# One transformer layer on one core: where the second batch's layer norm sits in the first head pair

**Trace summary.** One profiled execution on the slowest core, in us unless ns is written; L12 is line 12 of the kernel. 1 busy time (PEld: TensorE's weight loads), 2 busy tenths in 40 slices (PEclk: granted clock), 3 DMA queues, 4 the chain that ended last, 5 costly groups with the idle time before them and its releaser, 6 DMA issues.

```text
span 488.2 us, 11517 instructions
## 1 busy us (share of the span) xinstructions
PE 476.9 (98%) x3902; PEld 411.6 (84%) x3902; DVE 419.5 (86%) x708; ACT 362.2 (74%) x688; POOL 304.1 (62%) x363
## 2 busy tenths in 40 slices
PE   8999999999999999999999999999999999999896
PEld 8865788888988898888788998899888988889786
DVE  6569989989998898889988999889988999978556
ACT  1468787887788778877888688878887788684463
POOL 2223797888668866884468857885688656754100
PEclk9999999999999999999999999999999999999899
DMA  6500029432943295362622592349234933000003
GB/s 224 232 1 0 1 45 216 98 87 59 201 97 86 49 199 109 87 137 47 130 62 70 104 203 52 87 94 203 59 86 84 202 70 87 1 1 3 3 3 89
DMA packets 29485, 44.80 MB, mean 92 GB/s; under 512 B 3200, under 2 KB 21120, under 8 KB 29184
## 3 DMA queue, kind: packets, MB, share of 16 engines
q1 hardware_dynamic: 28896, 43.96, 38.8%
q10 hardware_dynamic: 544, 0.26, 0.2%
HBM read 6.46 MB, written 1.05 MB: 15 GB/s over the span
## 4 chain that ended last, share of the span: by engine, by line
PE 87%; DVE 8%; POOL 2%; ACT 2%; issue 1%; DVEq 0%; POOLq 0%; ACTq 0%
PE ps L741 24%; PE ps L725 21%; PE ps L707 11%; PE ps L708 11%; PE ps L639 5%; PE ps L788 3%; PE ps L634 2%; PE ps L933 2%; PE ps L911 2%; DVE neg_max L1491 1%; DVE pt_lo L1475 1%; PE ps L900 1%; PE ps L645 1%; PE ps L596 1%; POOL x L481 1%
## 5 line engine op out<-in xcount | busy, mean ns | idle before, releaser
L1475 DVE TENSOR_TENSOR pt_lo<-ps,pt_hi 128x512 fp32r<-128x512 f32 x256 | 163.5, 680 | 1.6 <-ACT pt_hi L1125 1.6
L1491 DVE TENSOR_REDUCE neg_max<-ps 128x1 f32<-128x1024 f32 x128 | 156.6, 1223 | 9.2 <-PE ps L712 5.4
L1125 ACT ACTIVATE pt_hi<-ps 128x512 fp32r<-128x512 f32 x256 | 138.9, 596 | 31.2 <-PE ps L725 31.1
L454 POOL TENSOR_SCALAR probs<-probs,inv_sum 128x1024 f32<-128x1024 f32 x128 | 144.6, 1130 | 26.7 <-POOL inv_sum L451 26.7
L741 PE MATMUL ps<-pt_hi,v_slot 128*128 128x256 f32 x512 | 149.9, 324 | 0.0
L1145 ACT ACTIVATE probs<-ps,neg_max 128x1024 f32<-128x1024 f32 x128 | 142.4, 1113 | 6.6 <-DVE neg_max L1491 4.8
L725 PE MATMUL ps<-ident,probs 128*128 128x128 f32 x1024 | 133.1, 273 | 0.6 <-DVE pt_lo L1475 0.5
L725 PEld LDWEIGHTS ps<-ident,probs 128*128 128x128 f32 x1024 | 117.0, 140 | 14.6 <-POOL probs L454 0.7
L741 PE MATMUL ps<-pt_lo,v_slot 128*128 128x256 f32 x512 | 127.7, 282 | 0.0
L451 POOL TENSOR_TENSOR inv_sum<-row_sum,powers 128x1 f32<-128x1 f32 x128 | 70.7, 552 | 88.5 <-ACT probs L1145 88.5
L741 PEld LDWEIGHTS ps<-pt_hi,v_slot 128*128 128x128 f32 x512 | 96.8, 189 | 9.6 <-issue 9.6
(11 more groups left out here) (149 smaller groups left out, 411.2 us busy)
## 6 DMA issues: line engine op xcount, KB each, us to landing
q_st<-arena SPq DMA_DIRECT2D x28, 256.0 KB, 3.7
k_hi<-arena SPq DMA_DIRECT2D x28, 256.0 KB, 5.1
k_lo<-arena SPq DMA_DIRECT2D x28, 256.0 KB, 5.3
v_slot<-v_all SPq DMA_DIRECT2D x14, 512.0 KB, 4.7
arena<-arena SPq DMA_DIRECT2D x28, 256.0 KB, 5.4
f_sb<-in_f SPq DMA_DIRECT2D x2, 1024.0 KB, 10.1
x<-in_tok SPq DMA_DIRECT2D x2, 512.0 KB, 7.4
w_slot<-in_w_pairs SPq DMA_DIRECT2D x8, 128.0 KB, 2.0
```

The lines of the kernel that those rows point to most:

```text
L454: pool.tensor_scalar(probs[:, t % 4, :], probs[:, t % 4, :], inv_sum[:, t % 4:t % 4 + 1], 1.0, ALU.mult, ALU.mult).then_inc(norm_done, 1)
L1125: act.activation(dst, ps[:, transposes_bank(t, a, drain), :].rearrange("p (j c) -> p j c", c=P), ACT.Copy).then_inc(hi_done, 1)
L1475: dve.tensor_tensor(pt_lo[at], ps[:, transposes_bank(t, a, drain), :].rearrange("p (j c) -> p j c", c=P), pt_hi[at].bitcast(F32), ALU.subt ...
L1491: dve.tensor_reduce(neg_max[:, t % 4:t % 4 + 1], ps[:, SCORES + 2 * (t % 2):SCORES + 2 * (t % 2) + 2, :].rearrange("p a c -> p (a c)"), AX ...
```

**Old kernel.**

| | before |
|---|---|
| time, median of 3 | 490.02 us |
| profiled execution: time, span | 490.05 us, 488.2 us |
| TensorE busy | 476.9 us (98%) |
| VectorE busy | 419.5 us (86%) |
| ScalarE busy | 362.2 us (74%) |
| GpSimd busy | 304.1 us (62%) |
| chain that ended last | TensorE 87%, VectorE 8%, GpSimd 2%, ScalarE 2% |
| granted TensorE clock, mean | 0.997 |

**Computes.**

```python
# x: token ids (2, 1024); D = 128, 8 heads of 64, 16 experts, groups of 16 tokens
h = relu(causal_depthwise_conv(fake_quant(emb)[x]))
y = layernorm(h)
q, k, v = split(y @ Wqkv.T)                       # Wqkv spectrally normalised
dots = (q @ k.T) * exp(temperature); dots[diagonal] = -max
h = h + softmax(dots) @ v @ Wo.T + b_out
z = layernorm(h)                                  # then the expert layer, by groups of 16 tokens
h = h + expert_ffn(z)
```

**Patch.** The second batch's statistics move from steps 2 to 5 (two tiles each) to steps 6 and 7 (four tiles each), the variances from step 6 to 7, and normalising from steps 9 to 12 (two tiles each) to steps 8 and 9 (four tiles each). On GpSimd, in the first pair, the split of a projection comes behind the row of its step instead of ahead of it, and the root for the second batch comes in step 7 (behind the row, ahead of the split) instead of step 6. The second batch's bias is added in the fourth pair's step 13 instead of the first pair's step 15. The last pair's layer norm is left as it was.

```diff
--- before.py
+++ after.py
@@ -446,7 +446,8 @@
             def divide(pair):
                 for k in range(2):
                     for t in range(SPH):
-                        split_qk(pair, k, t)
+                        if pair.i > 0:
+                            split_qk(pair, k, t)
                         wait_apart(pool, exp_done, pair.step0 + k * SPH + t + 1)
                         pool.tensor_tensor(inv_sum[:, t % 4:t % 4 + 1], row_sum[:, t % 4:t % 4 + 1],
                                            powers[:, 3 * NT:3 * NT + 1], ALU.pow).then_inc(recip_done, 1)
@@ -455,8 +456,10 @@
                                            1.0, ALU.mult, ALU.mult).then_inc(norm_done, 1)
                         if (k, t) == (0, 0) and pair.i == 0:
                             output_root()
-                        if (k, t) == (0, 6) and pair.i == 0:
-                            deviations(2)
+                        if pair.i == 0:
+                            if (k, t) == (0, 7):
+                                deviations(2)
+                            split_qk(pair, k, t)
                         if (k, t) == (0, 6) and pair.i == 7:
                             deviations(3)
                         if k == 1 and t < 2 and pair.i > 0:
@@ -469,7 +472,7 @@
                         if (k, t) == (1, 5) and pair.i == 0:
                             pool.wait_ge(attn_loaded, 32)
                             add_bias(0)
-                        if (k, t) == (1, 7) and pair.i == 0:
+                        if (k, t) == (1, 5) and pair.i == 3:
                             add_bias(1)
 
             run_pairs(pool, divide)
@@ -1419,23 +1422,33 @@
                                       group_max[rows, first:end].unsqueeze(2).broadcast_to(
                                           [ES, end - first, GROUP]), ALU.is_equal).then_inc(choose, 1)
 
-            def spread_norm(b, first, k, t):
+            def next_norm(k, t):
+
+                if k == 0 and t >= 6:
+                    if t == 6:
+                        dve.wait_ge(h_ready, 4)
+                    for i in range(4 * (t - 6), 4 * (t - 5)):
+                        tile_statistics(NT + i)
+                    if t == 7:
+                        variances(2)
+                elif k == 1 and t < 2:
+                    if t == 0:
+                        dve.wait_ge(rstd_done, 3)
+                    for i in range(4 * t, 4 * t + 4):
+                        normalise_tile(NT + i, x_hat[1][:, i, :], xhat_done)
+
+            def last_norm(k, t):
 
                 if k == 0 and 2 <= t < 6:
-                    if t == 2 and first:
-                        dve.wait_ge(h_ready, 4)
                     for i in (2 * (t - 2), 2 * (t - 2) + 1):
-                        tile_statistics(b * NT + i)
+                        tile_statistics(i)
                 elif k == 0 and t == 6:
-                    variances(2 if first else 3)
+                    variances(3)
                 elif k == 1 and 1 <= t < 5:
                     if t == 1:
-                        dve.wait_ge(rstd_done, 3 if first else 4)
+                        dve.wait_ge(rstd_done, 4)
                     for i in (2 * (t - 1), 2 * (t - 1) + 1):
-                        if first:
-                            normalise_tile(b * NT + i, x_hat[1][:, i, :], xhat_done)
-                        else:
-                            normalise_tile(b * NT + i, x2[:, b * NT + i, :], x2_done)
+                        normalise_tile(i, x2[:, i, :], x2_done)
 
             def add_output(first, bank):
 
@@ -1511,11 +1524,11 @@
                         if (k, t) == (1, 7) and pair.i in (0, 4):
                             dve.wait_ge(bias_added, 1 + pair.i // 4)
                         if pair.i == 0:
-                            spread_norm(1, True, k, t)
+                            next_norm(k, t)
                         elif pair.i == 7:
                             if k == 0 and t == 0:
                                 dve.wait_ge(work_read, pair.uses)
-                            spread_norm(0, False, k, t)
+                            last_norm(k, t)
 
             run_pairs(dve, pair_steps)
             drain = Pair(8)
```

**Effect.** The kernel needs nearly the same time, 0.31% more.

The changed kernel took 491.13 us (median of 9 runs, 490.73 to 492.18) against 489.44 us for the kernel before on the same chip (median of 9, 489.23 to 490.89): ratio 1.0031, 95% interval 1.002 to 1.0042. It is slower by about 1.6 us (the medians differ by 1.69 us).

A forecast was written before the change was run, and what follows sets the result against it. VectorE binds the first pair twice, TensorE everything behind; gains of 0.8 and 0.75 us are more than given back at steps 10 and 11. Sum +1.6 us at most, taken as +1.3: 491.3 us, range 489.2 to 492.6.

The forecast's parts named there:

- The early gain: First pair, 41 to 49 us: moving the second batch's statistics to steps 6 and 7 brings TensorE forward about 0.8 us.
- The late root: First pair, step 7: GpSimd's root for the second batch ends at about 63.1 us, where VectorE wants it at 61.6.
- The price of a pack: Steps 8 and 9: four normalised tiles take about 2.4 us, making VectorE's step 4.7 us against 3.69 us.
- The sum: Step 14 begins at about 79.6 us instead of 78.0; +1.6 us at most, taken as +1.3 for tiles finding GpSimd idle.
- The way to the other side: Normalising at nearer 0.3 us a tile, root in time, keeps VectorE within a step: 488.6 us; over 0.2% faster given 0.13.
- the two gains: About 0.8 us from moving the statistics early, and some 0.75 us no longer lost at step 13.
- The order of split and row: GpSimd, first pair: splits end 3 us later, at 73 us; the loads they release still land before the second pair.
- The bias in the fourth pair: Fourth pair: 2.4 us of GpSimd work, off the path.

The follow-up runs named there:

- the first four variants: Changed kernel with root ahead of row 7 (490.38 us), normalising at two tiles a step (489.98), splits ahead of rows (491.93), root first with one-column subtractions (487.89).

**Why the prediction was right.**

It gave 491.3 us, a range of 489.2 to 492.6 and slower as the likeliest; measured were 491.13 us against 489.44 us, with a ratio of 1.0031 (1.002 to 1.0042). That the two times lie 0.17 us apart is partly luck: the forecast added 1.3 us to the 490.02 us known for the kernel before, which took 0.58 us less this time, and the change cost 1.69 us. It is the size of the change, its direction and the places of the waits that came true.

**The main cause.** Four tiles normalised in each of two consecutive steps (two packs of four) do not fit. VectorE needs 2.33 us in a step for the maximum and the low halves; with four tiles it needs 4.7 us (2.33 + 2.37) where TensorE has 3.69 us of work, and VectorE starts the first pack 1.52 us late besides, for want of the root. It runs behind, TensorE's transposes wait for its low half twice (1.65 and 1.23 us, against one wait of 0.55 us before), and TensorE is the bound of everything after. With two tiles a step again and nothing else altered the kernel took 489.98 us, 1.15 us less; with GpSimd's splits ahead of its rows the packing is worth 3.1 us (491.93 against 488.81 us). The traces give 1.31 and 2.46 us for the two, measured at the last row maximum of the attention. By the same measure the whole change adds up: the statistics' new place, with the root and the bias moved, gained 0.54 us, the splits behind the rows cost 0.91 us, and the packing 1.31 us, together the 1.68 us by which the changed kernel is later.

**The early gain: right.** It said that taking the statistics out of steps 2 to 5, where VectorE is the chain, brings TensorE forward by 0.8 us. VectorE's low half of the query projection in step 4 began at 47.74 us after and at 48.50 us in a second trace of the kernel before, whose setup ends at the same time: 0.76 us, and TensorE's step 10 still began 0.82 us earlier (65.24 against 66.06 us). With the statistics moved and the normalising and splits as before, the kernel took 488.81 us against 489.68 us, though its trace keeps 0.54 us of the gain, as two pairs of tiles met GpSimd's work and took longer.

**The late root: right, but its price less than I then thought.** It had the root end at 63.1 us with VectorE wanting it at 61.6; less the 0.47 us by which the changed kernel's trace began later by chance than the one that the prediction read, it ended at 63.3 and was wanted at 61.8. With the root put ahead of GpSimd's row of step 7 the wait vanished and the kernel took 490.38 us, 0.75 us less (0.99 us by the traces), where I had expected 1.4 us less before that run. The second pack then ran beside other GpSimd work and took 2.86 us instead of 2.11.

**The price of a pack: right.** It gave 2.4 us for four tiles; they took 2.37 and 2.11 us.

**The sum: right, and the rounding down was not needed.** It had step 14 begin 1.6 us late and took 1.3 us, since some tiles should find GpSimd idle. TensorE's step 14 began at 80.01 us against 78.32 in the second trace of the kernel before, 1.69 us late, and the medians differ by 1.69 us. From the same traces: TensorE began step 10 0.82 us earlier, and its steps 10 to 13 took 14.77 us against 12.26, 2.51 us more, of which 2.33 us (2.88 − 0.55) are its waits. The 0.3 us were there in the packs, which took 4.48 us together and not twice 2.4, but the sum did not shrink by them: the root ended 0.2 us later than forecast, and in the kernel before step 14 began at 77.81 us and not at 78.0. The 0.75 us that it took for lost at step 13 in the kernel before, and gone after the change, were 0.84 us (that step took 3.67 us there, the next 2.84), and they are gone.

**The way to the other side: the root in time was not enough alone, with shorter tiles it was.** It said that with the root in time and tiles at 0.3 us the kernel takes 488.6 us. The root in time alone left it 0.75 us slower than before. With the root first and GpSimd's subtractions cut to one column (which leaves work out), the second pack took 1.10 us, near that figure, and the kernel 487.89 us, 1.74 us under the kernel before, where the two gains had been put at 0.8 and 0.75 us. The first pack still took 2.24 us; one long pack did not hold TensorE up.

**The order of split and row: half seen.** The prediction looked only at whether the loads behind the splits still land before the second pair. They do: the splits ended 3.1 us later, as it said, and TensorE waits for nothing but the low halves there. What it missed is that the order sets what GpSimd does while VectorE normalises. With tiles spread over steps 9 to 12, splits behind rows made the last two pairs take 1.62 and 1.42 us, against 1.41 and 0.59 us with splits ahead, and cost 1.2 us (0.91 by the traces). With the tiles packed the same order cost nothing: 491.13 against 491.93 us, and 0.24 us saved by the traces.

**The bias in the fourth pair: no cost seen.** GpSimd spends 2.39 us on it at 235.63 us; the windows from 184 to 284 us have TensorE busy 100% before and after, and the fifth pair's first row maximum begins 1.68 us later than in the second trace of the kernel before (241.28 against 239.60 us), as step 15 of the first pair did. It was not run apart.

**What lengthens a pack.** It is GpSimd's work at the same time. Of the first pack's four tiles the second and the fourth took 0.33 and 0.34 us, but the third 1.32 us: it began at 64.59 us, just behind GpSimd's subtraction of 64.52 us, and ended at 65.91 us, as that one did at 65.83. The first tile of the second pack took 1.34 us beside the subtraction of 68.39 us in the same way. The Trainium skill, page "SBUF — State Buffer", section "SBUF: two separate sides", describes such waits: VectorE, in its modes that use two ports, and GpSimd share a pair of ports as an exclusive lock, and whichever comes second waits out the other's whole instruction. The traces here agree in their times: one normalised tile took 333 ns at least, 338 at the median, and 1342 at most in the changed kernel, and an operation of 8 columns took 0.17 us with GpSimd idle but 0.82 us with a GpSimd subtraction running, ending with it (59.95 and 59.93 us). That it is a port, and not some other shared thing, no run here separates. The statistics were not lengthened: four tiles of them took 0.86 us in step 6 with GpSimd idle and 0.86 us in step 7 beside its row and copy.

**What to carry to other kernels.**

Work that is moved into a step must fit that step's own slack, by its duration next to the neighbours it will have there; four normalised tiles (2.4 us) in a step where VectorE had 1.36 us to spare (3.69 − 2.33), twice in a row, were a loss, four tiles' statistics (0.86 us) in the same kind of step a gain. When VectorE and GpSimd both work on SBUF, the order within GpSimd's queue is part of VectorE's duration: judge it by the overlap and not only by when its results are needed. A change of several parts is best taken apart: here one part won 0.5 to 0.9 us and another lost 1.2 to 3.1 us. Where every trace keeps the same pace behind the changed part, the start of one late instruction separates edits of a few tenths of a microsecond that medians of different sets do not.

**What was not expected of the hardware.**

- The start of an execution varies by 0.47 us with the same instructions: the eight warming matmuls and the product behind them took 3.51 + 0.23 us in one trace of the kernel before and 3.78 + 0.43 us in that of the changed kernel. The matmuls took 0.42 us each at first; in the first trace of the kernel before they were down to 0.27 us by 4.13 us, in that of the changed kernel and in the second trace of the kernel before they still took 0.42 us at 4.79 us. A difference of 0.1% between two single traces need not be the kernel's.
- The mean granted clock of executions of one kernel was mostly 1.000 to 0.997, and the lower ones took longer: of the runs of the kernel before beside the first four variants (25, one of them at 0.990 with 494.68 us), those at 0.999 or more had a median of 489.61 us and those from 0.995 up to there 490.36 us. In the first trace of before the dip lies at 455 to 465 us (granted clock 0.85), far from the change, and in the second trace there is none; the trace of the changed kernel has one at the same place (0.83).
- GpSimd's work, too, is lengthened beside VectorE's tiles: the root of one column, 0.55 us elsewhere, took 0.67 us beside the second pack of the run with one-column subtractions and 0.69 us beside the pair of tiles of step 12 in the kernel before. With the splits ahead and the tiles packed, the subtraction of the second split began 0.55 us behind its copy instead of 0.19 us, at 59.27 us, as VectorE's 8-column operation of 59.12 us ended; that this operation held it is not shown.
